# Layer 0's expert blocks with weights as the stationary side, and a quarter of the scan's state-by-C products on GpSimd

**Profile.** One profiled execution on the slowest core, in us unless ns is written; L12 is line 12 of the kernel. 1 busy time (PEld: TensorE's weight loads), 2 busy tenths in 40 slices (PEclk: granted clock), 3 DMA queues, 4 the chain that ended last, 5 costly groups with the idle time before them and its releaser, 6 DMA issues. The chain is left out here.

```text
span 1758.5 us, 29586 instructions
## 1 busy us (share of the span) xinstructions
PE 1299.7 (74%) x9162; PEld 709.3 (40%) x9162; DVE 1204.9 (69%) x2860; ACT 773.1 (44%) x1818; POOL 509.8 (29%) x431
## 2 busy tenths in 40 slices
PE   3378851798556566547759888669999999998987
PEld 2145630436322222312228722235555555555433
DVE  5967786532799999887745487577666666666433
ACT  1035530214333232247833288626666656665232
POOL 1835666030567665316530056410000000000000
PEclk7589985799899899679879999779999999999998
DMA  6161101015322110072225412111100000010100
GB/s 203 56 232 37 31 24 36 25 50 185 127 83 72 72 72 12 32 192 60 63 70 144 121 47 55 32 43 29 29 17 23 21 24 25 16 28 14 42 0 24
DMA packets 105244, 108.49 MB, mean 62 GB/s; under 512 B 16007, under 2 KB 85159, under 8 KB 104423
## 3 DMA queue, kind: packets, MB, share of 16 engines
q1 hardware_dynamic: 97991, 92.76, 17.6%
q0 software_dynamic: 7168, 14.69, 2.9%
HBM read 67.42 MB, written 31.59 MB: 56 GB/s over the span
## 5 line engine op out<-in xcount | busy, mean ns | idle before, releaser
L902 DVE TENSOR_REDUCE negmax<-ps 128x1 f32<-128x1024 f32 (+7 forms) x256 | 184.1, 750 | 68.0 <-PE ps L825 40.3
L868 ACT ACTIVATE probs<-ps,negmax 128x1024 f32<-128x1024 f32 (+7 forms) x256 | 187.7, 739 | 39.0 <-DVE negmax L902 38.5
L1970 ACT ACTIVATE probs<-masked,negmax 128x256 f32<-128x256 f32 (+1 forms) x256 | 143.9, 562 | 135.7 <-DVE negmax L2036 129.0
L1547 POOL TENSOR_TENSOR drive<-du,b_spread 128x1024 f32<-128x1024 f32 x64 | 150.4, 2354 | 143.6 <-DMA b_spread<-b_rows 76.4
L1497 PE MATMUL ps<-read,ident 128*128 128x512 f32 x256 | 128.6, 626 | 49.5 <-DVE read L1573 49.5
L825 PE MATMUL ps<-Q,K 128*128 128x512 bf16 (+3 forms) x384 | 117.6, 363 | 61.4 <-ACT probs L868 42.7
L1569 DVE TENSOR_TENSOR_SCAN state<-ps,drive 128x1024 f32<-128x1024 f32 x64 | 146.3, 2286 | 5.4 <-POOL drive L1547 5.4
L1898 PE MATMUL ps<-ident,probs 128*128 128x128 f32 x640 | 121.5, 288 | 31.0 <-ACT farT L1978 30.5
L1532 ACT ACTIVATE ps<-delta,A 128x1024 f32<-128x1024 f32 x64 | 71.6, 1118 | 163.9 <-DVE state L1569 163.9
L965 POOL MEMSET combT<- 128x2048 bf16 x1 | 1.8, 1804 | 460.4 <-POOLq L1778 460.4
L2036 DVE CUSTOM_DVE_ANT_0 masked<-ps,mask 128x256 f32<-128x256 f32 (+1 forms) x256 | 122.1, 477 | 1.1 <-PE ps L1885 1.1
(11 more groups left out here) (356 smaller groups left out, 2789.2 us busy)
## 6 DMA issues: line engine op xcount, KB each, us to landing
b_spread<-b_rows SPq DMA_DIRECT2D x32, 512.0 KB, 3.5
dispatch<-zero_rows SPq DMA_DIRECT2D x17, 512.0 KB, 8.1
xb<-dispatch SPq DMA_DIRECT2D x34, 256.0 KB, 3.2
results<-yo SPq DMA_DIRECT2D x34, 256.0 KB, 2.4
w<-in_L_w SPq DMA_DIRECT2D x32, 256.0 KB, 3.6
VR<-V SPq DMA_DIRECT2D x256, 32.0 KB, 1.9
qk_parts<-parts SPq DMA_DIRECT2D x8, 384.0 KB, 5.7
Q<-qk_parts SPq DMA_DIRECT2D x48, 64.0 KB
```

The costliest lines, as they stand in the source:

```text
L868: nc.scalar.activation(probs[:, u % PR, jt * P:T], src, ACT.Exp, bias=negmax[:, u % PR:u % PR + 1], accum_out=total[:, u % PR:u % PR + 1]) ...
L902: nc.vector.tensor_reduce(negmax[:, u % PR:u % PR + 1], src, AX.X, ALU.max, negate=True).then_inc(mx, 1)
L1547: nc.gpsimd.tensor_tensor(drive[:, n % 2, k, :], t.du[:, k, b * T:(b + 1) * T], bsp[:, n % RING, :], ALU.mult).then_inc(drived, 1)
L1970: nc.scalar.activation(probs[qt % 2][h][:, 0:m], masked[h][:, 0:m], ACT.Exp, bias=negmax[:, u:u + 1], scale=-1.0, accum_out=total[:, u:u + ...
```

**Timings so far.**

| what | value |
|---|---|
| time, median of 3 (lowest, highest) | 1760.95 us (1758.55, 1762.03) |
| the profiled execution: its own time | 1760.29 us |
| the profiled execution: span | 1758.5 us |
| busy: PE, DVE, ACT, POOL | 1299.7, 1204.9, 773.1, 509.8 us |
| layer 0's expert blocks run | from about 96 to 243 us |
| the scan runs | from about 451 to 703 us |

**Task.**

```python
# layer 0, experts
g = jnp.einsum('td,edf->tef', xt, Wg)
u = jnp.einsum('td,edf->tef', xt, Wu)
h = jax.nn.silu(g) * u
y = jnp.einsum('tef,efd->ted', h, Wd)
out = jnp.einsum('ted,te->td', y, combine)
...
# layer 1, scan
dA = jnp.exp(delta[..., None] * A)
dBu = delta[..., None] * u[..., None] * Bm[:, :, None, :]
def step(h, inp):
    dA_t, dBu_t, C_t = inp
    h = dA_t * h + dBu_t
    y_t = jnp.einsum('bdn,bn->bd', h, C_t)
    return (h, y_t)
...
y = y.transpose(1, 0, 2) + u * D
out = y * jax.nn.silu(res) @ W_out
```

**Patch.** In the scan, of every four units the one with n % 4 == 1 is "pooled": its two products of state and C are made by GpSimd, from a C row spread by a DMA into a buffer of its own (`c_spread`, for which the C rows are now stored to DRAM beside the B rows), into a buffer that reuses `g.xn`; TensorE sums them two units later. The state has two buffers, the second half of a pooled unit has its decay in the banks of C, the loops are unrolled, and all 16 gathers are issued after the last drive, into a buffer that reuses `g.xnT`. In the experts, ScalarE copies each block's up and gate weights (688 columns) to a double buffer padded to 384 columns each; they are the stationary side in 128-column pieces, the 128 rows are the moving side, and the hidden block comes out with the hidden dimension on partitions, so that the transposes and the copy after them are gone. The gate product has two banks.

```diff
-        brow = s.sb("b_row", [NS, 2, CH])
+        brow = s.sb("b_row", [2 * NS, 2, CH])
...
@@ -1442,9 +1442,11 @@
...
+        csp = s.sb("c_spread", [P, 2, T])
+        by_pool = g.xn[:].rearrange("p i d -> p (i d)").rearrange("p (k t) -> p k t", k=G)
         bsp = s.sb("b_spread", [P, RING, T])
         drive = s.sb("drive", [P, 2, G, T])
-        state = s.sb("state", [P, G, T])
+        state = s.sb("state", [P, 2, G, T])
         read = s.sb("read", [P, 2, G, T])
...
-        back = s.sb("back", [P, TILES, D])
+        back = g.xnT[:].rearrange("p (i d) -> p i d", d=D)
...
 
+        UNITS = B * NS
+        pooled = lambda n: 0 <= n < UNITS and n % 4 == 1
+        reads_before = lambda n: G * len([m for m in range(n) if not pooled(m)])
+        spreads_until = lambda n: len([m for m in range(n + 1) if not pooled(m)])
+        order = [m for n in range(UNITS) if not pooled(n) for m in ([n, n - 2] if pooled(n - 2) else [n])]
+        sums_until = lambda n: order.index(n) + 1
+
         @block.sync
         def _(sp):
-            for n in range(B * NS):
+            for n in range(UNITS):
                 b, m = n // NS, n % NS
                 if n >= RING:
                     sp.wait_ge(drived, (n - RING) * G + G)
                 sp.dma_start(bsp[:, n % RING, :], b_rows[m, b * T:(b + 1) * T].partition_broadcast(P)).then_inc(bloaded[n % RING], 16)
+                if pooled(n):
+                    j = n // 4
+                    if j >= 2:
+                        sp.wait_ge(pool_read, (j - 1) * G)
+                    sp.dma_start(csp[:, j % 2, :], b_rows[NS + m, b * T:(b + 1) * T].partition_broadcast(P)).then_inc(cloaded[j % 2], 16)
...
 
         @block.tensor
         def _(pe):
-            pe.sem_inc(summed, 1)
             pe.wait_ge(zeroed, 1)
             pe.wait_ge(g.const, CONSTANTS)
 
-            def spread_state(b, m):
-
-                n = m + b * NS
-                pe.wait_ge(readd, n * G + G)
+            def spread_state(n):
+                b, m = n // NS, n % NS
+                if n:
+                    pe.wait_ge(readd, reads_before(n))
+                if pooled(n - 1):
+                    pe.wait_ge(scand, n * G)
                 for half in range(2):
-                    mm = nc.tensor.matmul(ps[:, CB + half, :], t.seln[:, bass.ds(m + NS, 1), :].rearrange("k a p -> k (a p)"),
+                    mm = nc.tensor.matmul(ps[:, CB + half, :], t.seln[:, m + NS, :],
                                           t.bc[:, b * T + half * CH:b * T + (half + 1) * CH], start=True, stop=True)
                 mm.then_inc(spread, 1)
 
-            def sum_state(m, e, k):
-                pe.wait_ge(readd, m * G + (G + k + 1))
+            def sum_state(n, k):
+                if pooled(n):
+                    pe.wait_ge(pool_read, n // 4 * G + k + 1)
+                else:
+                    pe.wait_ge(readd, reads_before(n) + k + 1)
+                product = by_pool[:, k] if pooled(n) else read[:, n % 2, k, :]
                 for half in range(2):
-                    mm = nc.tensor.matmul(ps[:, Y + 2 * k + half, :], g.ident[:], read[:, e, k, half * CH:(half + 1) * CH],
+                    mm = nc.tensor.matmul(ps[:, Y + 2 * k + half, :], g.ident[:], product[:, half * CH:(half + 1) * CH],
                                           start=False, stop=False, skip_group_check=True)
                 if k == G - 1:
                     mm.then_inc(summed, 1)
 
             for b in range(B):
-                pe.wait_ge(ycopied, b * G)
+                if b:
+                    pe.wait_ge(ycopied, b * G)
                 for k in range(2 * G):
                     nc.tensor.matmul(ps[:, Y + k, :], zero[:, 0:P], zero[:], start=True, stop=False, skip_group_check=True)
...
+                spread_state(b * NS)
+                for n in range(b * NS, (b + 1) * NS):
+                    if pooled(n):
+                        continue
+                    sum_state(n, 0)
+                    if n + 1 < (b + 1) * NS and not pooled(n + 1):
+                        spread_state(n + 1)
+                    sum_state(n, 1)
+                    if pooled(n + 1):
+                        spread_state(n + 2)
+                    if pooled(n - 2):
+                        for k in range(G):
+                            sum_state(n - 2, k)
...
 
         @block.scalar
         def _(act):
...
+            for n in range(UNITS):
+                b, m = n // NS, n % NS
+                for k in range(G):
+                    bank = CB if pooled(n) and k else DB
+                    if bank == CB:
+                        act.wait_ge(readd, reads_before(n))
+                    elif n + k:
+                        act.wait_ge(scand, n * G + k - (1 if pooled(n - 1) and k == 0 else 0))
+                    nc.scalar.activation(wide(bank), t.delta[:, k, b * T:(b + 1) * T], ACT.Exp,
+                                         scale=t.A[:, k, m:m + 1]).then_inc(decayd, 1)
...
@@ -1542,36 +1572,47 @@
                 for n in range(b * NS, (b + 1) * NS):
                     pool.wait_ge(bloaded[n % RING], (n // RING + 1) * 16)
                     for k in range(G):
-                        if n:
-                            pool.wait_ge(scand, n * G + k)
+                        if pooled(n - 2):
+                            j = n // 4
+                            pool.wait_ge(scand, (n - 2) * G + k + 1)
+                            pool.wait_ge(cloaded[j % 2], 16 * (j // 2 + 1))
+                            if n >= 6:
+                                pool.wait_ge(summed, sums_until(n - 6))
+                            nc.gpsimd.tensor_tensor(by_pool[:, k], state[:, n % 2, k, :], csp[:, j % 2, :],
+                                                    ALU.mult).then_inc(pool_read, 1)
+                        if n >= 2:
+                            pool.wait_ge(scand, (n - 2) * G + k + 1)
                         nc.gpsimd.tensor_tensor(drive[:, n % 2, k, :], t.du[:, k, b * T:(b + 1) * T], bsp[:, n % RING, :],
                                                 ALU.mult).then_inc(drived, 1)
-
...
+            for i in range(TILES):
+                nc.gpsimd.indirect_dma_start(back[:, i, :], None, expert_out,
+                                             bass.IndirectOffsetOnAxis(ap=r.gather[:, i:i + 1], axis=0)).then_inc(got, 16)
 
         @block.vector
         def _(dve):
 
-            dve.sem_inc(scand, G)
-            dve.sem_inc(readd, G)
             nc.vector.memset(zero[:], 0.0).then_inc(zeroed, 1)
             for b in range(B):
...
+                for n in range(b * NS, (b + 1) * NS):
+                    e = n % 2
+                    for k in range(G):
+                        dve.wait_ge(decayd, n * G + (k + 1))
+                        dve.wait_ge(drived, n * G + (k + 1))
+                        if pooled(n - 2):
+                            dve.wait_ge(pool_read, n // 4 * G + k + 1)
+                        elif n >= 2:
+                            dve.wait_ge(readd, reads_before(n - 2) + k + 1)
+                        nc.vector.tensor_tensor_scan(state[:, e, k, :], wide(CB if pooled(n) and k else DB), drive[:, e, k, :], 0.0,
+                                                     ALU.mult, ALU.add).then_inc(scand, 1)
+                        if pooled(n):
+                            continue
+                        dve.wait_ge(scand, n * G + (k + 1))
+                        dve.wait_ge(spread, spreads_until(n))
+                        last = n - 4 if pooled(n - 2) else n - 2
+                        if last >= 0:
+                            dve.wait_ge(summed, sums_until(last))
+                        nc.vector.tensor_tensor(read[:, e, k, :], state[:, e, k, :], wide(CB), ALU.mult).then_inc(readd, 1)
+                dve.wait_ge(summed, (b + 1) * NS)
...
@@ -2398,7 +2439,7 @@
 
     s = open_scope(nc, g)
     ps = g.ps
-    GB, UB, XT, AT, YB = 0, 1, 2, 3, 4
+    GB, UB, XT, YB = (0, 3), 1, 2, 4
     FT = -(-hidden // P)
     WIDE = FT * P
     size = lambda j: min(P, hidden - j * P)
@@ -2412,21 +2453,20 @@
         mix = head_mixing(nc, g, s, mixing, FIRST, LAST)
         xb = s.sb("xb", [P, SLOTS, 4, D])
         xT = s.sb("xT", [P, 2, 4 * P])
-        act_g = s.sb("act_g", [P, 2, hidden])
+        act_g = s.sb("act_g", [P, 2, WIDE])
         a = s.sb("a", [P, 2, WIDE])
-        aT = s.sb("aT", [P, 2, WIDE])
+        wn = s.sb("w_block", [P, 2, 2, WIDE])
         yo = s.sb("yo", [P, 2, 4, D])
...
@@ -2504,29 +2544,25 @@
             def up_proj(n):
                 q, k = n // 4, n % 4
                 pe.wait_ge(tcopied, q + 1)
-                if n:
-                    pe.wait_ge(ad, n)
-                e = owners[q][k]
-                rowsT = xT[:, q % 2, k * P:(k + 1) * P]
-                nc.tensor.matmul(ps[:, GB, 0:hidden], rowsT, w[:, 0, bass.ds(e * hidden, hidden)], start=True, stop=True).then_inc(up, 1)
```

(92 more changed lines are left out.)

**Estimate beforehand.** VectorE was taken to bound the scan, and TensorE to be nearly full in the first layer's experts. The scan nets about -12 us, the experts -1 to +1, giving 1749 us, range 1739 to 1757.

**After the run.** Run time went down by 1.2%.

| | before | after |
|---|---|---|
| time, median (lowest, highest), us | 1759.75 (1756.43, 1762.03) | 1741.03 (1740.07, 1743.08) |
| span of the profiled execution, us | 1758.5 | 1741.3 |
| mean granted TensorE clock | 0.894 | 0.874 |
| busy PE, DVE, ACT, POOL, us | 1299.7, 1204.9, 773.1, 509.8 | 1309.3, 1183.8, 782.1, 545.9 |

The ratio is 0.988, 95% interval 0.9857 to 0.9902. The time fell by 18.7 us between the medians, and by some 21 us (17 to 25) by the ratio and its interval; 12 were forecast.

The account below looks back on a forecast made before the run.

Parts of the forecast that it names:

- the experts were put at nothing: First layer's experts: TensorE's extra work and the shorter way between hidden blocks nearly cancel, -1 to +1 us left.
- The products that leave VectorE: State scan: 16 of 64 products move to GpSimd beside its drives, taking 19.5 us from VectorE's path.
- What the scan gives back: Scan's end and between batches: gather wait 8 us and late sums 2 lost, gating products 3 regained; scan about -12.
- waiting for the gathers at the end: Scan's end: all 16 expert-row gathers stand behind GpSimd's last drive; exposed wait put at 8 us.
- late sums: Between the scan's batches: the pooled products' late sums add about 2 us.
- regained at the gating products: Between the scan's batches: two gating products, 5.14 us beside drives and 2.4 without, give about 3 us back.
- TensorE gains 7 us of work in a stage where it is nearly full: First layer's experts: twelve pieces at 0.14 us replace 1.49 us, adding 0.17 us x 40 to nearly full TensorE.
- a shorter way cancels it: First layer's experts: one transpose and copy fewer between hidden blocks, gate product ahead; nearly offsets TensorE's 7 us.
- The fear of ScalarE: Experts: ScalarE's weight copies and owner loads delay activations; with TensorE's extra pieces 16 us lost, 1765 us; slower: 0.05.

**Why the prediction came out too small.**

The forecast was 1749 us, 12 us less than before; measured were 1741.03, 18.7 us less. The direction held, and the time lies near the lower end of the range of 1739 to 1757. The gain was under-called because the experts were put at nothing.

- **The products that leave VectorE, 16 x 1.221 = 19.5 us.** Right: 78.1 us fell to 58.6, because the 48 that stayed kept 1.22 us each, and GpSimd's 16 products at 2.35 us each fitted beside its drives. The Trainium skill, "GPSIMD Engine Reference", section "Elementwise — side-by-side cycle accounting", gives 4497 ns for an elementwise addition of 2048 elements in fp32; this case's trace agrees for the multiplication, with 4510 ns for the kernel's 2048-wide product, and has 2347 ns at 1024.
- **What the scan gives back.** Said: 8 us waiting for the gathers at the end, 2 for late sums, 3 regained at the gating products, net -12. Measured in the stage: 5.2, 6.8 and 2.8, with 3.4 us of short gaps gone too, net -13.7. At the end of each batch GpSimd's product is summed behind the last one of VectorE, so the wait for the sums went from 2.1 to 5.5 us, twice. At the second batch this hides a part of the wait for the gathers: without it VectorE would have stood ready 3.4 us earlier and waited, by estimate, 8.6 us for them. Read so, the gathers were put nearly right, the late sums cost 3.4 us at the first batch where 2 were put, and the gaps were not foreseen; that the net came so close is partly luck. With the scan's part alone the kernel took 1751.8 us against 1763.8 before on the same chip.
- **The experts: TensorE gains 7 us of work in a stage where it is nearly full, and a shorter way cancels it.** This is the step that failed, in both halves. The size: a piece was taken as 0.83/6 = 0.14 us, but the duration of such a row runs past the start of the product behind it (1.50 us against 1.34 for twelve pieces). Start to start, twelve pieces take 1.34 us, 0.112 each, less than the 1.49 us of the transposes and wide products that they replace: TensorE's work fell by 0.15 us x 40 = 6 us. The premise: TensorE was busy for 114.0 of the 140 us from 110 to 250 and was read as nearly full, though VectorE was busy for 111.7 of them. With one gate piece made twice in each block, 9 us more work on it, the experts ended 0.7 us later than in the whole change and 3.8 us later than in a kernel with the same experts and nearly the same clock. The Trainium skill, "Perfetto Trace Analysis", section "Identifying the Most-Contended Engine", says that the busy share of matmuls is not a good measure of how close a kernel is to roofline; this case's trace agrees so far that TensorE, busy for 81% of the stretch, took up more than half of the added work without a longer time.
- **What set the pace instead.** The way from hidden block to hidden block, across the engines. VectorE's long operations of the head mixing stand in one order with the hidden products, and its hidden product waited for a chain through the other engines: transposes, gate product, up product, silu. In the new form the transposes are gone and the gate product runs before the hidden block is there, and such a wait of VectorE for TensorE fell from a mean of 1.68 us (13 waits, 21.8 us) to 1.01 (19 waits, 19.2 us). Its idle time ahead of its two expert operations fell from 38.6 to 25.7 us, and the experts' end came 12.2 us earlier. How much of this each half of the edit gives is read where all kernels had the full clock, over the last 20 blocks: 67.47 us before, 64.03 in the new layout with the gate product held back until the hidden block before it was made, 60.30 in the whole change. So the layout gives 3.4 us and the order 3.7, about half each. Of the layout's 3.4 about 1 us, by estimate, is TensorE's smaller work: 4.5 us more of it in these blocks cost 1.6 us, and the layout takes 3 us away. Over the whole stage the kernel with the gate product held back ended 10.3 us after the whole change and only 1.9 before the old one, but it ran at a granted clock of 0.83 from 110 to 170 us, where the old kernel had 0.91 to 1.00, so these two numbers do not divide the gain.
- **The fear of ScalarE.** Its weight copies of 0.76 us, and its loads of owners, were the strongest way to a slower kernel. They cost nothing that shows: the copies run up to two blocks ahead, of the 20.0 us that VectorE stood ahead of its hidden products 19.2 were spent waiting for TensorE and none for ScalarE, and of the 14.6 us that TensorE stood ahead of its pieces 13.2 were spent waiting for VectorE and none for a copy.
- **What was not foreseen.** The stage gains add to 25 us, the span lost 17.2. In the profiled run of the change 4.6 us went between the first product after layer 0 and the first scan, at a granted clock of 0.50 and 0.78 where before had 0.66 and 0.90. Both kernels without the scan's part took 132.9 us for this stretch, and all four with it took more: 134.9 us with that part alone, at the clock of before in the first window, 134.3 with the gate product held back, 134.7 with one piece made twice, and 137.5 in the change. With the scan's part alone the 2.0 us lie in layer 1's expert products, which had a granted clock of 0.90 where before had 0.95. So this loss goes with the clock of the single execution; whether the scan's part brings it about is not shown. Another 3 to 4.5 us went in layer 2 in every kernel that had the scan's part (423.2 to 424.8 us instead of 420.3), and 0.4 in the one without it; why is open. These losses, and the 3 us that the same experts code ended later in the change than alone, are of the size by which the parts do not add: alone they gave 12.0 and 17.4 us on their chip, together 18.7 on another.

The main cause of the measured time: the scan's stage gave 13.7 us where 12 were forecast, and the experts gave 12.2 us that were forecast as zero, because VectorE got its operand sooner; about 8 us of this were lost again in other stages.

**What to carry to other kernels.**

Where engines run in a fixed interleaved order, price a change by the way between two visits of the pacing engine (what must happen on the others before its operand is ready), not by the sum of work on a busy one. A spare bank that lets one of two products start before the operand of the other is free can be worth as much as removing transposes and a copy: here 3.7 us against 3.4 over 20 blocks. Compare such variants only where they had the same clock: over the whole stage the same two kernels seemed to say 10.3 against 1.9. And take a matmul's cost from start to start of neighbours; the duration of a grouped row overlaps the product behind it.

**What the runs showed of the hardware.**

- Weights as the stationary side in 128-column pieces, padded from 344 to 384 columns, took 0.18 us more in each block than rows as the stationary side with 344 moving columns: two products of 344 take 0.58 us each, six matmuls of 128 columns (twelve records) 1.34 us in all. They save three transposes of 0.11 us each, so that the block is 0.15 us shorter.
- GpSimd products beside VectorE's scans and products from PSUM slowed neither: 2284 ns a scan and 1221 ns a product, as before. VectorE's gating products with both operands in SBUF took 1221 ns, but one of the four took 4007 ns before, at 574.1 us, where GpSimd's drives ran beside it; after, with no drive there, all four took some 1.2 us.
- The same experts code ended at 232.1 and at 235.2 us in two kernels whose granted clock differed between 110 and 150 us (1.00 and 0.91 against 0.83 and 0.91, in windows of 20 us). Once both had the full clock they kept the same pace, 60.3 us for the last 20 blocks. A difference of 3 us between parts and whole can be the clock alone.
